# A graph layer on one core: logarithm and exponential moved ahead of a copy, and the second copy of odd groups moved to ScalarE

**Profile.** How to read it: one execution, slowest core, us unless ns; L and a number is a source line. 1 busy time by engine, 2 the same in 40 slices (tenths; PEclk the granted TensorE clock), 3 DMA queues, 4 the chain that set the end, 5 groups by cost and what they waited for, 6 DMA issues and landing times.

```text
span 962.2 us, 26821 instructions
## 1 busy us (share of the span) xinstructions
PE 865.5 (90%) x6056; PEld 732.8 (76%) x6056; DVE 889.6 (92%) x3111; ACT 804.2 (84%) x2450; POOL 668.8 (70%) x964
## 2 busy tenths in 40 slices
PE   4999999999965999998999999999999999999997
PEld 1677777777754888877888878888887888888886
DVE  8999999999988899999999989999999888888887
ACT  2999999999993888888888888888888888888885
POOL 3766666666623777777777777777777777777772
PEclk9999999999995999999999999999999999999998
DMA  3788888888853566666666666666666666666663
GB/s 116 245 295 291 285 298 284 295 288 292 297 216 117 143 177 174 168 169 173 170 172 167 165 172 170 168 171 168 171 170 166 181 173 175 172 173 174 171 176 95
DMA packets 199471, 188.60 MB, mean 196 GB/s; under 512 B 21585, under 2 KB 172489, under 8 KB 199415
## 3 DMA queue, kind: packets, MB, share of 16 engines
q1 hardware_dynamic: 183063, 154.43, 51.9%
q0 software_dynamic: 16352, 33.52, 14.6%
HBM read 110.98 MB, written 76.89 MB: 195 GB/s over the span
## 4 chain that ended last, share of the span: by engine, by line
issue 29%; POOL 23%; PE 22%; DVE 10%; ACT 9%; DMA 5%; POOLq 0%; ACTq 0%; DVEq 0%
POOL a_h L920 23%; PE p_q L785 7%; PE p_rank L741 6%; DMA a_h<-h_rows,a_idx 5%; ACT n_h L705 3%; ACT n_q L694 3%; PE p_hT L773 2%; PE p_tab L762 2%; PE p_rank L1103 1%; ACT a_off L1043 1%; ACT n_hT L689 1%; DVE t_left L844 1%; PE p_q L1076 1%; DVE t_slots L841 1%; PE p_tab L1094 1%
## 5 line engine op out<-in xcount | busy, mean ns | idle before, releaser
L920 POOL DMA_INDIRECT a_h<-h_rows,a_idx x495 | 475.7, 961 | 150.9 <-issue 143.5
L1037 ACT ACTIVATE a_T<-p_tab 128x512 f32<-128x512 f32 x256 | 152.8, 597 | 64.9 <-PE p_tab L1097 53.9
L1076 PEld LDWEIGHTS p_q<-a_res,a_hot 128*98 128x98 f32 x1024 | 139.4, 165 | 35.2 <-DVE a_mean L991 9.7
L1076 PE MATMUL p_q<-a_res,a_hot 128*98 128x132 f32 x1024 | 159.2, 278 | 7.7 <-DVE a_res L997 5.5
L1043 ACT ACTIVATE a_off<-iota_f,place_col 128x98 f32<-128x98 f32 x512 | 161.9, 367 | 4.8 <-DVE place_col L938 4.8
L705 ACT ACTIVATE n_h<-n_x,n_bias,n_rstd 128x128 f32<-128x128 f32 (+1 forms) x392 | 160.3, 481 | 0.4 <-POOL n_bias L594 0.4
L1086 PE MATMUL p_hT<-a_q,a_T 98*128 98x128 f32 x1024 | 157.2, 276 | 0.7 <-ACT a_T L1037 0.7
L1094 PE MATMUL p_tab<-ident,a_h 128*128 128x128 f32 x512 | 104.8, 286 | 45.6 <-DMA a_h<-h_rows,a_idx 33.3
L1086 PEld LDWEIGHTS p_hT<-a_q,a_T 98*128 98x128 f32 x1024 | 136.1, 192 | 1.6 <-ACT a_T L1037 1.1
L1103 PE MATMUL p_rank<-kv_w,a_T 128*128 128x256 f32 x512 | 132.6, 382 | 0.0
L1103 PE MATMUL p_tab<-kv_w,a_T 128*128 128x256 f32 x512 | 131.7, 380 | 0.0
(11 more groups left out here) (124 smaller groups left out, 1541.2 us busy)
## 6 DMA issues: line engine op xcount, KB each, us to landing
a_q<-q_rows SPq DMA_DIRECT2D x256, 98.0 KB
a_x<-in_x SPq DMA_DIRECT2D x255, 98.0 KB
out<-a_out SPq DMA_DIRECT2D x255, 98.0 KB
n_x<-in_x SPq DMA_DIRECT2D x48, 512.0 KB, 4.2
h_rows<-n_h SPq DMA_DIRECT2D x48, 512.0 KB, 5.0
q_rows<-n_q SPq DMA_DIRECT2D x48, 512.0 KB, 5.7
a_h<-h_rows,a_idx POOLq DMA_INDIRECT x495
n_x<-in_x SPq DMA_DIRECT2D x1, 384.0 KB
```

The lines of the kernel that those rows point to most:

```text
L920: pool.indirect_dma_start(a_h[:, b, j, :], None, h_dram, bass.IndirectOffsetOnAxis(ap=columns_now[:, at + j:at + j + 1], axis=0)).then_inc ...
L1037: act.activation(a_T[:, bh % 2].rearrange("p a b -> p (a b)"), p_aT[bh % 2][:], ACT.Relu).then_inc(sa_Tc, 1)
L1076: last = pe.matmul(p_sum[0:BUCKET, j * W:(j + 1) * W], a_hot[:, bp, j, :], a_res[:, c, j, :], start=True, stop=True)
```

**Timings so far.**

| what | value |
|---|---|
| time, median of 3 | 961.77 us (961.41 to 961.95) |
| the profiled execution's own time | 963.9 us |
| its span in the profile | 962.2 us |
| 90 to 150 us: busy PE, DVE, ACT, POOL | 56.62, 59.62, 56.16, 40.53 of 60 us |
| 210 to 270 us: busy PE, DVE, ACT, POOL | 56.90, 59.58, 58.59, 39.20 of 60 us |
| granted clock of TensorE in both stretches | 1.00 |

**Computes.**

```python
h = jnp.maximum(_layernorm(x, axis=-1), 0.0)
q = (h[src] @ qW).reshape(-1, 4, 32)
k = (h[dst] @ kW).reshape(-1, 4, 32)
v = (h[dst] @ vW).reshape(-1, 4, 32)
e = exp(clip(einsum('ehd,ehd->eh', q, k), -10, 10))
att = e / (segment_sum(e, src)[src] + 1e-08)
out = x + segment_sum((att[:, :, None] * v).reshape(-1, 128), src)
```

**Change tried.** In each step ScalarE takes the logarithm and the exponential of group g ahead of `keep()`, the copy of the first half of group g-2, and no longer behind it. The second half is copied by ScalarE for all odd groups too (`handed`), and by VectorE for the even ones below 36. In the steps of VectorE that have no such copy (g-3 handed), the statistics of the last of a group's eight blocks follow the other seven at once; in the others they stay behind `place`.

```diff
+        def handed(g):
+            return g >= HANDED or g % 2 == 1 and g > 0
@@ VectorE, step(g)
                     moments(g, 0, EG - 1)
-                if dense(g - 3) and g - 3 < HANDED:
+                    if handed(g - 3):
+                        moments(g, EG - 1, EG).then_inc(sn_stats, 1)
+                if dense(g - 3) and not handed(g - 3):
                     keep(g - 3)
                 if ranked:
                     place(g)
-                if dense(g):
+                if dense(g) and not handed(g - 3):
                     moments(g, EG - 1, EG).then_inc(sn_stats, 1)
@@ ScalarE, step(g)
                 if dense(g2):
                     turn(1)
-                    keep()
                 if dense(g):
                     b, parts = g % GB, parts_of(g)
                     act.wait_ge(sn_var, 2 * g + 2)
...
                     act.activation(n_rstd[0:parts, b, :], n_ln[0:parts, b, :], ACT.Exp,
                                    scale=-0.5).then_inc(sn_rstd, 1)
+                if dense(g2):
+                    keep()
                 if dense(g1):
                     norm(4, EG)
-                if dense(g2) and g2 >= HANDED:
+                if dense(g2) and handed(g2):
                     keep_last()
```

**Estimate beforehand.** The prediction took a loop of TensorE's work (5.13 us) plus unhidden copy latency to set the 5.42 us step. Adding 18 x 0.02 = 0.4 us, it forecast 962.3 us, between 959.5 and 967.0.

**Outcome.** The kernel needs nearly the same time, 0.17% more.

The changed kernel takes 965.02 us (median of 15 runs, 963.74 to 966.38); the kernel before, in runs beside it, 962.70 us. The ratio is 1.0017, with a 95% interval of 1.0010 to 1.0023: slower by 1.6 us by the ratio (the two medians lie 2.3 us apart), within the range given (959.5 to 967.0 us). The ratio lies under the 0.2% that the chances went by, though its interval reaches beyond it. The profiled execution took 964.53 us, its span 962.8 us.

The account below looks back on a forecast made before the run.

Parts of the forecast that it names:

- the chances: For the whole kernel's time: faster by over 0.2% with 0.17, within 0.2% with 0.53, slower with 0.30.
- What sets the step: Step of 5.42 us: a loop of 5.13 us of TensorE's work plus copy latency its next transposes don't hide.
- VectorE, busy 59.6 of 60 us, is not the limit: In the step, VectorE is never idle, but nothing on TensorE waits for it; taking 18 copies off it gives nothing.
- Odd groups' second copy has room on ScalarE: ScalarE, 18 odd groups: an added copy of about 0.48 us fits, as logarithm and exponential fill its 0.35 us wait.
- The sum, 18 times 0.02, or 0.4 us more: Odd groups' steps go to 5.44 us, even ones stay at 5.42; over 18 groups 0.4 us more.
- The variance comes early enough: Logarithm starts about 0.9 us earlier in the step; the variance can move up too, as GpSimd's chain starts from the exponential.
- strongest way to slower: Variance some 0.3 us late in 18 groups, first copy and TensorE waiting: 5.4 us more, about 967 us.

**Why the prediction was right, and which term of it was too small.**

The main cause of the outcome: TensorE and ScalarE's copy of a group's first projected half form a loop that sets the step, and relieving VectorE does not touch it. With the eight table matmuls moved into TensorE's wait of 0.29 us, and nothing else changed, the kernel before went from 963.1 to 955.5 us (ratio 0.9927) and its step from 5.42 to 5.19 us, with as many copies on VectorE as before. The 1.6 us lost (ratio 1.0017) come from the new order on ScalarE, and in it from the steps at the start and at new tables, where the logarithm waits for its variance and the copy stands behind it. That order alone gave 1.0017, the same ratio as the whole change; the handed copies alone gave 0.9998.

**What sets the step.** The prediction took it to be 5.13 us of TensorE's work plus the part of the copy's latency that its next transposes don't hide. This was right: the step stayed at 5.43 us with the gap at 0.26 to 0.30 us, though VectorE had 2.8 us less to do in 60; and when the gap was filled, the step fell to 5.19 us, within 0.06 us of that work. The sum of 5.13 us and the gap was read from the step itself, so its agreement with 5.42 us shows nothing; the runs do.

**VectorE, busy 59.6 of 60 us, is not the limit.** Right. After the change it waits for TensorE 39 times, 10.1 us in all between 40 and 290 us, where it had waited once. That alone could be the work it was freed of; but with the new order alone, every copy still on VectorE, it waits 36 times, 8.2 us in all, and the step is 5.42 to 5.43 us as before, with the same gap of 0.30 us on TensorE.

**Odd groups' second copy has room on ScalarE.** Right while TensorE sets the step: the time from one copy of a first half to the next is 5.40 and 5.45 us in turn, where it was 5.42. It has no room beyond that. With TensorE's wait filled, the kernel with the handed copies took 962.2 us (ratio 0.9996) and the one without them 955.5 us. What the change hands over is a cost that only TensorE's wait hides.

**The sum, 18 times 0.02, or 0.4 us more.** This is the term that was too small: 1.6 us were measured. It held only the steady steps, and these cost less than it said: from 104 to 159 us, ten steps, the delay against the kernel before grows by 0.06 us. So the forecast of a small loss came out for a reason that was not in its sum, and its range, not the sum, holds the result. Missing were the first copy, 1.01 us later (28.06 to 29.07 us), since the logarithm ahead of it first waits 0.49 us for its variance, and the two steps at which a new table begins, where TensorE has less to do: before, they were 4.97 us, and now 5.40, the logarithm waiting again (0.34 us in the first). Part of that is given back in two steps that were 0.3 us longer before, for a reason that stays open; either half of the change alone shortens them as well.

**The variance comes early enough.** Right in the steady steps, where it ends at 158.75 us and the logarithm starts at 159.25, and wrong at the first copy and at the new tables. The prediction had this wait as its strongest way to slower, at 0.3 us in each of 18 steps, about 967 us; it came in a few steps, not in 18. The Trainium skill, PSUM — Partial Sum Buffer, section Engine vs sequencer instructions, states that ScalarE's queue is strictly first in, first out; the trace agrees, with the copy at 99.55 us behind the logarithm, for which ScalarE had been idle 0.34 us, though the copy's projection had ended at 98.59 us. With the old order kept in the first eight steps the time was 964.8 us (1.0014), which doesn't tell whether the first copy's delay was spared or only moved to a later step. Its trace has 0.46 us lost where the order switches, at 61 us. So by this one trace about half of the 1.01 us is the one-time price of moving the logarithm ahead of a copy.

Two later expectations, on the handed copies together with the moved table matmuls, fell for one reason: they took the mean of ScalarE's 4.96 and 5.43 us, 5.20 us, for the step once TensorE's wait was filled. The steps measured were 5.38 and 5.44 us with the old order and 5.28 and 5.43 us with the new one. With the old order, ScalarE's long step delays TensorE's transposes (by 0.47 us), TensorE's own work follows from there, and ScalarE then waits for it in its short step (0.33 us).

**What to carry to other kernels.**

Ahead of relieving the busiest engine, look for two engines that each show a short wait for the other once a step: here the step was work plus latency, and the remedy was independent work put into the wait. A busy share near 100% doesn't settle which engine sets the step; an engine that stands idle while the step stays as it was is not the one that sets it. Moving one small operation ahead of a copy was nearly free in the steady steps here but was paid at the start and in the irregular ones, so a sum over steady steps needs those edges as a term of its own. Work that alternated between long and short steps cost nearly the long one in each with the old order (5.38 and 5.44 us), as TensorE had no slack to bridge them.

**What the runs showed of the hardware.**

VectorE's busy time holds time in which it is held up by GpSimd. In the kernel before, VectorE's comparison `e_one` beside GpSimd's multiplication `e_unit`, in a step of the groups below 36 and in one of those above:

```profile
154.15 1.90 POOL L570 TENSOR_TENSOR e_unit<-e_hot,unit_b 128x1024 bf16<-128x1024 bf16 x1
...
155.65 0.67 DVE L628 TENSOR_TENSOR e_one<-ranks_b,e_row 128x512 bf16<-128x512 bf16 x1
...
257.50 1.90 POOL L570 TENSOR_TENSOR e_unit<-e_hot,unit_b 128x1024 bf16<-128x1024 bf16 x1
...
258.40 1.27 DVE L628 TENSOR_TENSOR e_one<-ranks_b,e_row 128x512 bf16<-128x512 bf16 x1
```

The one at 258.40 us lasts 1.27 us and ends 0.27 us after `e_unit` does; the one at 155.65 us, which starts later beside its `e_unit`, lasts 0.67 us and again ends 0.27 us after; in the kernel with the table matmuls moved, where it starts as `e_unit` ends, it lasts 0.41 us. So the 59.6 of 60 us were partly waiting: with 0.26 us less of it in a step, the same operations fit into 5.19 us, and with the new order alone the same 0.41 us left VectorE idle at the old step of 5.43 us. The Trainium skill, SBUF — State Buffer, section Who interferes with whom, states that a `tensor_tensor` of VectorE with both inputs in SBUF contends with a GpSimd instruction that reads SBUF; the trace agrees, by these three durations of one instruction.
